# Decoding the two row tiles of a batch one at a time, in nearly every batch of a sparse graph attention kernel

**Trace summary.** The page is one execution under the profiler, slowest core; times in us unless marked ns, Lnnn a source line. Parts: engine busy times, 40 slices in busy tenths (PEclk is TensorE's granted clock), DMA queues, the critical chain, the costliest instruction groups (busy, mean ns, idle before and its releaser), DMA issues.

```text
span 803.2 us, 8941 instructions
## 1 busy us (share of the span) xinstructions
PE 505.6 (63%) x1823; PEld 229.1 (29%) x1855; DVE 600.5 (75%) x3125; ACT 526.7 (66%) x371; POOL 512.5 (64%) x522
## 2 busy tenths in 40 slices
PE   3777566676665576766666676675766577766421
PEld 3652122232222232322222222232322233322221
DVE  7956678767777768777779778768776797768984
ACT  3879667676767667676767767676666667676300
POOL 4753776656656665577667666656777655657771
PEclk9898766656767676676576867658656765667555
DMA  8999999999999999999999999999999999999410
GB/s 333 426 380 397 406 403 409 408 409 409 407 407 409 408 408 402 402 397 394 382 405 407 391 399 401 384 410 396 390 392 397 388 395 391 406 395 380 130 37 15
DMA packets 40903, 299.31 MB, mean 373 GB/s; under 512 B 11052, under 2 KB 14034, under 8 KB 24464
## 3 DMA queue, kind: packets, MB, share of 16 engines
q1 hardware_dynamic: 22976, 276.83, 85.5%
q0 software_dynamic: 15328, 17.58, 7.0%
q10 hardware_dynamic: 2544, 4.33, 1.6%
HBM read 304.31 MB, written 8.65 MB: 390 GB/s over the span
## 4 chain that ended last, share of the span: by engine, by line
DMA 68%; ACT 12%; issue 9%; DVE 8%; PE 3%; POOLq 0%; ACTq 0%; DVEq 0%
DMA adj_buf<-in_adj 67%; ACT mask_buf L467 10%; DVE x_all L821 3%; PE banks L1049 1%; ACT work L431 1%; DVE stats L560 1%; PE banks L1018 1%; ACT gathered L446 1%; DMA x_all<-in_x 1%; ACT work L441 0%; PE banks L1008 0%; PE banks L1090 0%; DVE mv_all L564 0%; DVE newton L579 0%; DVE newton L577 0%
## 5 line engine op out<-in xcount | busy, mean ns | idle before, releaser
L467 ACT ACTIVATE mask_buf<-adj_buf,minus_half 128x2048 bf16<-128x2048 int32 x252 | 493.1, 1994 | 207.4 <-DMA adj_buf<-in_adj 206.8
L361 POOL DMA_INDIRECT gathered<-table,index x448 | 448.5, 1001 | 243.5 <-issue 145.8
L1049 PE MATMUL banks<-mask_buf,bit_ident 128*128 128x512 bf16 x992 | 377.1, 526 | 117.0 <-ACT mask_buf L467 108.8
L1049 PEld LDWEIGHTS banks<-mask_buf,bit_ident 128*128 128x128 bf16 x1024 | 108.4, 124 | 332.1 <-ACT mask_buf L467 193.2
L821 DVE SCALAR_TENSOR_TENSOR x_all<-gathered,weight,x_all 128x128 f32<-128x128 f32 x512 | 157.8, 348 | 7.3
L636 DVE MAX8 words<-banks 128x8 f32<-128x512 f32 x64 | 44.7, 699 | 130.0 <-PE banks L1049 130.0
L1047 PE MATMUL banks<-key_rows,ones_b 3*128 3x512 bf16 x64 | 32.9, 514 | 113.4 <-ACT mask_buf L467 112.9
L1090 PE MATMUL banks<-x_all,one_hot 128*128 128x128 f32 x128 | 43.1, 438 | 17.9 <-DVE x_all L821 17.9
L1047 PEld LDWEIGHTS banks<-key_rows,ones_b 3*128 3x128 bf16 x64 | 6.1, 96 | 142.1 <-ACT mask_buf L467 140.2
L640 DVE MAX8 words<-rest 128x8 f32<-128x512 f32 x64 | 44.5, 695 | 2.2
L638 DVE MATCH_REPLACE8 rest<-words,banks 128x512 f32<-128x512 f32 x64 | 43.6, 681 | 0.0
(11 more groups left out here) (162 smaller groups left out, 532.6 us busy)
## 6 DMA issues: line engine op xcount, KB each, us to landing
adj_buf<-in_adj SPq DMA_DIRECT2D x128, 2048.0 KB, 18.7
gathered<-table,index POOLq DMA_INDIRECT x448, 6.5
table<-gathered ACTq DMA_DIRECT2D x4, 1040.0 KB, 15.2
x_all<-in_x SPq DMA_DIRECT2D x3, 1024.0 KB, 10.8
out<-x_all SPq DMA_DIRECT2D x2, 1280.0 KB, 23.5
x_all<-in_x SPq DMA_DIRECT2D x2, 512.0 KB, 5.1
out<-x_all SPq DMA_DIRECT2D x1, 1024.0 KB, 25.5
w_gathered<-table,w_index POOLq DMA_INDIRECT x24
```

Of the source, the lines that this page charges most:

```text
L361: nc.gpsimd.indirect_dma_start(g_cols[buf][:, k, :], None, table, bass.IndirectOffsetOnAxis(index[:, buf, k:k + 1], 0), bounds_check=N, oo ...
L467: nc.scalar.activation(mask_buf[:, u], adj_buf[:, u], ACT.Sign, bias=minus_half[:]).then_inc(mask_ready, 1)
L1049: ins = mm(bank, bit_ident[:, h * PART_BITS + c], mask_buf[:, u, c * BIT_COLS:(c + 1) * BIT_COLS], start=False, stop=(h == PARTS - 1 and c ...
```

**Timings so far.**

| what | value |
|---|---|
| time, median of 3 runs | 804.38 us (803.25 to 806.06) |
| profiled execution, its own time | 805.01 us |
| profiled execution, span | 803.2 us |
| VectorE busy | 600.5 us (75%) |
| ScalarE busy | 526.7 us (66%), of it 493.1 us in the sign steps |
| GpSimd busy | 512.5 us (64%), of it 448.5 us in the 448 gathers |
| TensorE busy | 505.6 us (63%) |
| chain that ended last | DMA 68%, ScalarE 12%, issue 9%, VectorE 8%, TensorE 3% |
| device memory | 390 GB/s over the span |

**Task.**

```python
h = jnp.maximum(_layernorm(x, axis=-1), 0.0)       # x: (8192, 128) f32
h = h @ W                                          # W: (128, 128)
s_src, s_dst = h @ a[:128, 0], h @ a[128:, 0]
e = leaky_relu(s_src[:, None] + s_dst[None, :], 0.2)
e = jnp.where(adj > 0, e, -9e15)
return x + softmax(e, axis=1) @ h
```

**Patch.**

`BY_TILE` lists the batches decoded tile by tile. It held 30 and 31 and now holds 1 to 31. Nothing else is edited; `indexed` counts the signals of the index accordingly.

```diff
-BY_TILE = (30, 31)
+BY_TILE = tuple(range(1, 32))
```

**Forecast.** The prediction took the loads of adj to bound the kernel and VectorE's added work to fit in its idle time. The sum on the path was 0 us, giving 804.6 us, between 801.5 and 808.5 us.

**Effect.** The edit cost 0.61% of the run time.

The changed kernel took 810.88 us (median of 10 runs), beside 805.97 us for the kernel before on the same chip: a ratio of 1.0061, 95% interval 1.0046 to 1.0076. It is slower by about 4.9 us.

A forecast was written before the change was run, and what follows sets the result against it.

The forecast's parts named there:

- The loads of `adj` bound the kernel, and VectorE is not on that chain: Chain of waits: successive loads of one place start 22.60 us apart; VectorE is off it, idling 92.7 us for TensorE.
- The second pass costs VectorE about 3.1 us a batch: VectorE's decode in 29 batches: short instructions added, 20.6 us a batch against 17.6 us, some 90 us of busy time.
- VectorE still keeps pace: VectorE in the batches: idle time shrinks from 4.2 to about 1.1 us each; banks and signs leave room when late.
- The gathers of tile 0 start about half a batch sooner, and nothing on the chain waits for them: Gathers in the steady stage: earlier start, but results are used two batches later, so no gain on the chain.
- The sum on the path is 0 us: Whole kernel: no net change, give or take a few tenths of a microsecond for late tail entry or gather traffic.
- The strongest way to the other side: VectorE's instructions stretch during gathers, its batch reaches 23.0 us against 22.6 us, ending near 816 us; chance of slower 0.22.

**Why the prediction was wrong.**

**The outcome and its main cause.** The kernel became slower by 4.9 us (810.88 against 805.97 us, ratio 1.0061), 2.4 us above the top of the forecast range of 801.5 to 808.5 us. The cause is that the split decode makes VectorE's program longer by 21 instructions a batch, 609 in all. While `adj` streams in with the DMA share at 1.0, the loads come a little later (ScalarE waits 203.7 us for them in place of 199.2 us), and this stage bounds the kernel. The number that shows it: with the old order of work and 22 short writes a batch put into VectorE's program behind a branch that jumps over them, the kernel took 812.33 us, a ratio of 1.0076 (1.0057 to 1.0095), with VectorE's busy time unchanged. With the same writes executed, without any signal, the ratio was 1.0062. In each of these the instruction queue q14 carried 45 packets in place of 40.

**Where the time goes.** The kept traces have the start of each packet, and they point to the fetching. One packet comes for about every 125 instructions of VectorE, so its packets can be told from the rest by counting its instructions: 25 before, 30 in the changed kernel, with 15 for other engines in both. Take the 110 intervals from one load of `adj` to the next, from the 17th load on. In the kernel before, the 19 intervals that follow one in which a VectorE packet starts last 6.27 us on average, the other 91 last 5.53 us, and behind the packets of other engines it is 5.51 us. In the changed kernel it is 6.29 us for 24 intervals and 5.54 us for 86. With the 22 writes jumped over it is 6.20 us for 25 and 5.56 us for 85. So about 0.74 us is lost behind each packet of VectorE's program, in the kernel before too, and five more make 3.7 us of the 4.3 us by which the last load is issued later. The difference stays when the load's place within its batch is allowed for (0.8 us over nine of the traces). This is a coincidence in time and not a change of one thing alone, but it points the same way in all ten traces of kernels that VectorE does not bound.

**The loads of `adj` bound the kernel, and VectorE is not on that chain: right.** After the change DMA still holds 68% of the chain.

**The second pass costs VectorE about 3.1 us a batch: right.** A batch takes it 20.7 us in place of 17.6 us.

**VectorE still keeps pace: right.** Its wait for words from 200 to 700 us fell from 92.7 us to 27.4 us and did not vanish. Four long searches a batch, which made VectorE nearly as late, gave 1.0009 (0.9994 to 1.0023).

**The gathers of tile 0 start about half a batch sooner, and nothing on the chain waits for them: right.** From batch 3 to batch 29 the first of them now starts 11.2 us ahead of the complete index of its batch (the median; half a load cycle is 11.3 us), where it started 1.0 us behind it before. It gained nothing and cost nothing: with the split decode but the gathers left as they were the ratio was 1.0056 (1.0037 to 1.0076), beside 1.0061, and with the eight other gathers of each batch issued ahead of the six of tile 0 and nothing else changed it was 0.9990.

**"The sum on the path is 0 us": the step that failed.** It priced instructions by the time of the engine that executes them and took idle time of that engine as free. What a longer program of VectorE does to the loads was no term of the sum. That term measured 4.9 us in the changed kernel and 6.4 us with 22 writes a batch jumped over (812.33 against 805.95 us), where VectorE had no more work than before.

**The strongest way to the other side, VectorE becoming the bound, near 816 us: the direction came, not the mechanism.** A kernel in which VectorE can't keep pace looks different: with 22 short writes a batch run from a loop in VectorE's program it took 835.8 us, TensorE's weight loads waited 161.7 us for VectorE's weighted sums, and ScalarE's wait for the loads fell to 96.7 us. In the changed kernel that wait grew.

**Fetching and its price.** The trace shows the fetching: five packets more for 609 instructions more. The Trainium skill, "Runtime: NRT & Kernel Launch", section "Instruction fetch mechanics", says that each engine's sequencer drives a DMA queue of its own to fetch its program while it runs, at a cost "mostly hidden". For VectorE itself and for GpSimd's program the runs agree: with the writes jumped over VectorE idled 117.1 us beside 119.7 us, and 23 more short writes a batch on GpSimd gave 0.9999 (0.9985 to 1.0012). For the loads of `adj` it isn't hidden when the program is VectorE's: 4.9 us, and the measurement decides.

**What stays open.** Why 0.7 to 1 us a packet, and why VectorE's alone. The bandwidth can't be it: 0.04 MB at 390 GB/s is 0.1 us, an estimate from the page of the profile. Nor is it the time of the packets themselves: most of VectorE's took about 0.33 us each, 1.6 us for five even if all the loads stood still meanwhile, again an estimate. The profile doesn't say which of the 16 DMA engines brings which packet, so whether VectorE's packets fall to one that finishes each load last, or stall something else, isn't shown.

**What to carry to other kernels.**

In an unrolled kernel bound by its DMA traffic, idle time of VectorE isn't free for many small instructions: count instructions, not only their microseconds, and compare the packets on the instruction queues. About 610 to 640 more of them cost 0.6 to 0.8% here, while 116 long ones with as much busy time cost 0.1% (0.23% at most, by the interval). When a slowdown shows up as a longer wait for DMA while nobody waits for the engine that was given the work, put the same number of instructions there behind a branch that is never taken; it tells the program's length from its work in one run.

**What the runs showed of the hardware.**

- A longer program of VectorE slows loads by other DMA queues even if it isn't executed: 1.0076 with 22 instructions a batch jumped over, 1.0062 with them executed. About as many more on GpSimd (667) gave 0.9999, with the same five packets more.
- VectorE's program came in packets of 8 KB, one for about every 125 of its instructions, and the interval between two loads of `adj` behind such a packet was 6.27 us on average in place of 5.53 us (kernel before).
- Semaphore signals of VectorE cost the loads nothing: 11 a batch or none gave 1.0061 and 1.0062.
- A turn of a loop on VectorE, with two writes of 0.07 us each and a wait for its own signal against a register, took 0.52 us.
